# Half of the f16 casts of x move from ScalarE to VectorE, and GpSimd's x_lo runs three groups ahead of step 1's index instead of two

## The edit

Groups with an even number are cast by ScalarE as before, those with an odd number by VectorE, with a semaphore for each. VectorE's cast stands behind `residual` and ahead of `add_high(n-1, 1)`. GpSimd's lead AT_X_LO goes from AT_1 + 2 to AT_1 + 3, so that its iteration n ends with x_lo(n+20). Each engine now waits for the xin chunk at each of its casts.

```diff
-    AT_X_HI, AT_X_LO = AT_1 + 3, AT_1 + 2
+    AT_X_HI, AT_X_LO = AT_1 + 3, AT_1 + 3
...
-        xhi_ready = sem("xhi_ready")
+        xhi_even = sem("xhi_even")
+        xhi_odd = sem("xhi_odd")
...
# ScalarE
             def x_hi(n):
                 b, g = divmod(n, G)
                 k = g // CPC
-                if g % CPC == 0:
-                    act.wait_ge(xin_in[k % XS], 16 * (NCH // XS * b + k // XS + 1))
+                act.wait_ge(xin_in[k % XS], 16 * (NCH // XS * b + k // XS + 1))
                 wait_count(act, step1_done, n + 1 - XH)
                 nc.scalar.copy(xhi[:, n % XH, :, :].rearrange("p c j -> p (c j)"),
                                xin[:, k % XS, g % CPC * TPB:(g % CPC + 1) * TPB, :].rearrange("p c j -> p (c j)")
-                               ).then_inc(xhi_ready, 1)
+                               ).then_inc(xhi_even, 1)
...
-                if n + AT_X_HI < ALL:
+                if n + AT_X_HI < ALL and (n + AT_X_HI) % 2 == 0:
                     x_hi(n + AT_X_HI)
...
# VectorE
+            def x_hi(n):
+                b, g = divmod(n, G)
+                k = g // CPC
+                dve.wait_ge(xin_in[k % XS], 16 * (NCH // XS * b + k // XS + 1))
+                wait_count(dve, step1_done, n + 1 - XH)
+                nc.vector.tensor_copy(
+                    xhi[:, n % XH, :, :].rearrange("p c j -> p (c j)"),
+                    xin[:, k % XS, g % CPC * TPB:(g % CPC + 1) * TPB, :].rearrange("p c j -> p (c j)")
+                ).then_inc(xhi_odd, 1)
...
                 if 0 <= n + AT_5 - 1 < ALL:
                     residual(n + AT_5 - 1)
+                if n + AT_X_HI < ALL and (n + AT_X_HI) % 2 == 1:
+                    x_hi(n + AT_X_HI)
                 if 0 <= n - 1 < ALL:
                     add_high(n - 1, 1)
...
# GpSimd
             def x_lo(n):
                 g = n % G
-                pool.wait_ge(xhi_ready, n + 1)
+                pool.wait_ge(xhi_odd if n % 2 else xhi_even, n // 2 + 1)
```

More of the change, by code:

```diff
@@ L329, in _ @@
             nc.scalar.copy(h32xh[:], h32[:]).then_inc(h32x_ready, 1)
-            for n in range(XH):
+            for n in range(0, XH, 2):
                 x_hi(n)
@@ L333, in _ @@
                 f1_hi(n)
-                x_hi(n + XH)
+                if n % 2 == 0:
+                    x_hi(n + XH)
             act.wait_ge(consts_in, 16 * (2 + CA))
@@ L410, in residual @@
                                                ALU.mult, ALU.add).then_inc(y_ready, 1)
+            for n in range(1, XH, 2):
+                x_hi(n)
             for n in range(CONSTS_AT):
                 f1_lo(n)
+                if n % 2 == 1:
+                    x_hi(n + XH)
             dve.wait_ge(wT_hi, 1)
```

## The program it belongs to

```python
f1 = jnp.einsum('bchw,wk->bchk', x, H)
f2 = jnp.einsum('bchw,hk->bckw', f1, H)
f3 = v[:, None, None, :, :] * f2[None]                       # v: (2, 64, 64)
f4 = jnp.einsum('poc,pbchw->pbohw', W, f3)                   # W: (2, 256, 256)
f5 = jnp.sign(f4) * jnp.maximum(jnp.abs(f4) - T[:, None, None, :, :], 0.0)
f6 = f5.sum(axis=0)
f7 = jnp.einsum('bchw,wk->bchk', f6, H) / n                  # n = 64
f8 = jnp.einsum('bchw,hk->bckw', f7, H) / n
return f8 + x
```

## Baseline

| what | value |
|---|---|
| median of 3 runs | 2503.91 us (2503.27 to 2505.43) |
| profiled execution: its own time / span in the profile | 2505.37 us / 2503.6 us |
| granted TensorE clock, whole span | 0.992 of full speed |
| busy ScalarE (ACT) | 2379.4 us, 95% |
| busy TensorE (PE) | 2345.0 us, 94% |
| busy VectorE (DVE) | 2173.8 us, 87% |
| busy GpSimd (POOL) | 2080.1 us, 83% |
| cast of x on ACT (L295), 512 times | 318.6 us, 623 ns each |
| x_lo on POOL (L446), 512 times | 594.4 us, 1162 ns each |

### One profiled run, no edit

One profiled execution on the slowest core, in us unless ns is written; L12 is line 12 of the kernel. 1 busy time (PEld: TensorE's weight loads), 2 busy tenths in 40 slices (PEclk: granted clock), 3 DMA queues, 4 the chain that ended last, 5 costly groups with the idle time before them and its releaser, 6 DMA issues.

```text
span 2503.6 us, 54169 instructions
## 1 busy us (share of the span) xinstructions
PE 2345.0 (94%) x19465; PEld 1396.3 (56%) x19465; DVE 2173.8 (87%) x4098; ACT 2379.4 (95%) x5127; POOL 2080.1 (83%) x2052
## 2 busy tenths in 40 slices
PE   6999999999999999999999999999999999999995
PEld 4455555555555555555555555555555555555553
DVE  5789888888888888888888888888888888888885
ACT  7999999999999999999999999999999999999983
POOL 6988888888888888888888888888888888888862
PEclk8999999999999999999999999999999999999998
DMA  5255555555555555555555555555555555555546
GB/s 140 77 168 158 173 166 164 176 157 175 165 165 175 158 175 163 167 173 158 176 162 168 171 159 177 160 169 170 160 177 159 171 168 161 177 158 173 144 118 176
DMA packets 800312, 407.01 MB, mean 163 GB/s; under 512 B 12464, under 2 KB 800048, under 8 KB 800048
## 3 DMA queue, kind: packets, MB, share of 16 engines
q1 hardware_dynamic: 800048, 403.56, 54.6%
HBM read 269.29 MB, written 134.22 MB: 161 GB/s over the span
## 4 chain that ended last, share of the span: by engine, by line
POOL 33%; PE 25%; ACT 17%; DVE 16%; issue 8%; DMA 0%; SPq 0%; ACTq 0%
POOL f L454 12%; POOL xlo L446 11%; POOL f6lo L471 10%; DVE f7lo L399 7%; PE ps L203 6%; ACT over L318 6%; ACT under L320 5%; DVE over L386 5%; PE ps L242 5%; PE ps L231 5%; PE ps L228 5%; PE ps L229 5%; ACT ps L317 4%; DVE over L393 4%; POOL f6hi L464 1%
## 5 line engine op out<-in xcount | busy, mean ns | idle before, releaser
L454 POOL TENSOR_TENSOR f<-over,under 128x512 f32<-128x512 f32 x512 | 652.1, 1274 | 368.7 <-DVE over L393 368.7
L228 PE MATMUL ps<-wTlo,f2hi 128*128 128x512 f16 x2048 | 776.6, 379 | 8.7 <-DVE f2lo L378 8.6
L229 PE MATMUL ps<-wThi,f2hi 128*128 128x512 f16 x2048 | 776.6, 379 | 0.0
L386 DVE SCALAR_TENSOR_TENSOR over<-ps,vt,over 128x256 f32<-128x256 f32 x1024 | 495.0, 483 | 279.6 <-ACT under L320 259.4
L231 PE MATMUL ps<-wThi,f2lo 128*128 128x512 f16 x2048 | 609.6, 379 | 0.0
L446 POOL TENSOR_TENSOR xlo<-xin,xhi 128x512 f16<-128x512 f32 x512 | 594.4, 1162 | 10.8 <-ACT xhi L295 10.8
L471 POOL TENSOR_TENSOR f6lo<-f,f6hi 128x512 f16<-128x512 f32 x512 | 594.4, 1161 | 0.1
L320 ACT ACTIVATE under<-ps,neg_vt 128x256 f32<-128x256 f32 x1024 | 583.2, 570 | 0.0
L318 ACT ACTIVATE over<-ps,neg_vt,vt 128x256 f32<-128x256 f32 x1024 | 576.3, 563 | 0.0
L317 ACT ACTIVATE ps<-ps,vt 128x256 f32<-128x256 f32 x1024 | 463.6, 453 | 73.9 <-PE ps L231 57.5
L393 DVE SCALAR_TENSOR_TENSOR over<-ps,neg_vt,over 128x256 f32<-128x256 f32 x1024 | 486.3, 475 | 0.7
(11 more groups left out here) (33 smaller groups left out, 3635.9 us busy)
## 6 DMA issues: line engine op xcount, KB each, us to landing
xin<-in_x_dram SPq DMA_DIRECT2D x256, 512.0 KB, 4.3
xy<-in_x_dram SPq DMA_DIRECT2D x256, 512.0 KB, 6.4
out_dram<-xy SPq DMA_DIRECT2D x256, 512.0 KB, 5.4
under<-in_W_dram SPq DMA_DIRECT2D x2, 256.0 KB, 3.0
h<-in_h_outer_dram SPq DMA_DIRECT2D x1, 64.0 KB, 1.7
ident<-in_eye_dram SPq DMA_DIRECT2D x1, 64.0 KB, 5.5
h<-in_h_inner_dram SPq DMA_DIRECT2D x1, 64.0 KB, 4.0
h32q<-in_h_outer_dram SPq DMA_DIRECT2D x4, 16.0 KB, 3.1
```

What stands on the lines that cost most here:

```text
L228: nc.tensor.matmul(bank, f2hi[:, n % 2, k, half, :], wTlo[:, half, :], start=(half == 0), stop=False)
L229: nc.tensor.matmul(bank, f2hi[:, n % 2, k, half, :], wThi[:, half, :], start=False, stop=False)
L386: nc.vector.scalar_tensor_tensor(over[:, n % FR, k, :], ps[:, S3[r % 4], 0:C], vt[:, 1, 0, at:at + 1], over[:, n % FR, k, :], ALU.max, ALU ...
L454: nc.gpsimd.tensor_tensor(f6[:, n % 2, :, :].rearrange("i k o -> i (k o)"), over[:, n % FR, :, :].rearrange("i k o -> i (k o)"), under[:, ...
```

## Measured

Slower: a run takes 7.7% more time than it did.

The kernel after takes 2696.54 us (median of 4 runs, 2695.81 to 2697.72) against 2503.92 us before: 1.077 times as long, interval 1.075 to 1.0787. That is 193 us slower, where 104 us faster was forecast. The profiled execution has a span of 2694.7 us and a granted TensorE clock of 0.994.

A forecast was written before the change was run, and what follows sets the result against it. The prediction held a ring through x_lo and ScalarE to bound the 4.74 us group; with engine needs of 4.36 to 4.57 it expected 4.54, 0.20 less over some 510 groups, 104 us: 2400 us, range 2350 to 2450.

The forecast's parts named there:

- the price of VectorE's cast of x: VectorE, odd groups: 0.30 to 0.60 us a cast, 0.15 to 0.30 on average, raising its need from 4.27 to 4.42-4.57.
- the ring through x_lo: Loop through all engines via GpSimd: 9.50 us for two groups, 4.75 each; the lead spreads it to about 3.2.
- ScalarE's own need: ScalarE in the steady loop: hardly waits, so needs some 4.66 us of the 4.74 us group before the change.
- The cast frees ScalarE: ScalarE: moving every second cast takes off 0.52 us in odd groups, 0.26 on average, so 4.66 falls to 4.40.
- the 4.36 that the prediction had: TensorE's need in us a group: the 4.74 us period less its 0.38 us wait for xlo.
- Averages of odd and even groups: ScalarE and VectorE loads alternate between groups; it averages out only in part, giving 4.54 us a group.
- The named other side: Alternation not averaging plus copy disputing SBUF with GpSimd: 4.95 and 4.70 us groups, 4.83 average, 2545 us; slower 0.07.

## Afterwards

### Why the prediction was wrong

**The main cause.** The step that failed is the price of VectorE's cast of x, 0.30 to 0.60 us, and its place in the sum, half of it in every group. Undisturbed the cast does cost that: 0.42 us long, 0.34 us between starts. But in the loop it takes 1.43 us, 1.36 between starts, because it starts just after GpSimd has begun x_lo (1.16 us) and stands still until that ends. The prediction's sum had nothing for such a wait. Moved to a place where x_lo is in its last 0.1 us and GpSimd will then wait, the same instruction takes 0.42 us and the kernel 2399.1 us instead of 2696.5. In a form with one input from PSUM, at the old place and begun in the same hundredth as x_lo, it takes 0.68 us, and the kernel 2520.0 us.

**Why the length counts in full.** The cast stands on a ring of two groups: cast, the threshold's add_high and f7_lo on VectorE, steps 4 and 3 on TensorE, the threshold on ScalarE, then VectorE's work up to the next odd cast. Two groups take 10.31 us in the kernel as changed and 9.55 with the form that reads PSUM, and the difference of 0.76 us is that of the casts between starts, 1.36 and 0.60. So the ring is 8.95 us plus the cast. TensorE is seen waiting on it, 1.4 us for f7_lo in every second group.

**What the wait and the place each cost.** Splitting the casts costs 292 us, from 2404.5 us with the further lead alone to 2696.5. By the ring, an undelayed cast of 0.34 us between starts would give 9.29 us for two groups, so the wait of 1.36 - 0.34 = 1.02 us costs 1.02 / 2 x some 510 groups = 260 us of these. This is an estimate; no run has the short cast at the old place. It leaves about 30 us for the place with a short cast. With one of 0.60 us between starts the place costs 112 us, measured: 2520.0 us ahead of add_high, 2407.8 behind f7_lo.

**The hardware in it.** The Trainium skill, "SBUF — State Buffer", section "Who interferes with whom", says that VectorE has one pair of SBUF ports of its own and shares a second with GpSimd, that a copy or cast in a 2-port mode takes both, and that whichever instruction issues first keeps the shared pair while the other "fully blocks". The traces agree: the cast ends 0.28 us after x_lo's end when it started 0.01 us behind its start, and 0.29 us after it when it started 0.14 us behind. When the cast began 0.06 us ahead of x_lo, the cast took 0.42 us and x_lo 1.36 instead of 1.16. The form with one input from SBUF and one from PSUM isn't held up, as that section says too. That the port is the mechanism rests on the page; the traces show the wait and which form has it.

**The further lead ends the ring through x_lo: right, and worth more than reckoned.** With the lead alone TensorE's wait for x_lo is gone and the kernel takes 2404.5 us, 101 us less. The prediction held that ScalarE hardly waits and needs 4.66 us a group; with the lead alone it runs at 4.54. The step at fault was to take ScalarE's own need as the period less its recorded waits. A wait is recorded only from the end of one instruction to the start of the next, and instructions of an unbroken row start some 0.1 us before the last has ended, so a row with waits in it is credited with less idle time than it has. The starts show it. From ScalarE's f7_hi cast (L326) to the next L317 it is 0.74 us in the mean before and 0.53 in the median with the lead alone. Those 0.2 us of a group were waiting for step 3:

```profile
1203.15 0.63 ACT L326 CAST f7hi<-ps 128x512 f16<-128x512 f32 x1
1203.96 0.45 ACT L317 ACTIVATE ps<-ps,vt 128x256 f32<-128x256 f32 x1 [0.18 <-PE ps L231]
```

**The cast frees ScalarE: right, and worth little.** With the cast at the better place ScalarE is no longer the bound, but TensorE is, at 4.53 us a group (2100 / 464), and not at the 4.36 that the prediction had. It had taken off the wait of the weight loads for x_lo, 0.38 us a group, while earlier matmuls were still running for part of it. The matmuls themselves sat idle before step 1 for only 93.3 / 443 = 0.21 us a group, in the kernel before, 200 to 2300 us:

```profile
L203 PE MATMUL ps<-h32xh,xhi 128*128 128x128 f16 x1772 | 250.0, 222 | 93.3 <-POOL xlo L446 76.7
```

That leaves 4.74 - 0.21 = 4.53, what was measured. So the split brings at best 5 us over the lead alone (2399.1 against 2404.5, with intervals of the ratios that overlap).

**Averages of odd and even groups: wrong in size.** The prediction let VectorE's cast count half in every group, held that the unevenness averages out in part, and came to 4.54 us a group, no more than the busiest engine's average need. On the ring of two groups the whole cast counts for every two groups, while VectorE waits for ScalarE twice in each even group, 0.3 us a time. In the form that reads PSUM the cast cost 0.60 us between starts. By averages VectorE then needs 4.27 + 0.30 = 4.57 us a group, and with the cast ahead of add_high the kernel took 4.77.

**The named other side.** The prediction did name a dispute over SBUF with GpSimd, with a chance of 0.07 for slower and a time of 2545 us. It priced that as a slight lengthening of the groups. It should have asked which GpSimd instruction runs at the cast's moment: GpSimd's operations are 0.6 to 1.3 us long, so a wait for one of them is up to three times the cast itself. The forecast of 2400 us is by luck the time of the kernel with the cast moved, whose bound is TensorE at 4.53 us a group; in the kernel as it was changed that sum lacked 1.0 us a cast. Its last steps are also off by a few us (0.20 us for some 510 groups is 102 us, not 104, and 4.83 us a group gives some 2550 us, not 2545); nothing hangs on that.

### What to carry to other kernels

Before work goes to VectorE beside a busy GpSimd, look at the form of the instruction: a copy or cast from SBUF to SBUF, the quickest when alone (0.42 us here), may wait for GpSimd's whole running instruction, while a slower form with a PSUM operand (0.68 us) did not in any of 220 casts. Put such a cast where GpSimd is known to be waiting, best just ahead of the operation that it waits for.

In a balanced pipeline, ask on which ring a new instruction stands before its average load is added up; behind the operation that feeds another engine it was nearly free, ahead of it it cost its whole length for every two groups. And undo the parts of a change one by one: this one held a gain of 4% and a loss of 12%, and the whole gain came from the one-digit change of the lead.

### What the runs showed of the hardware that was not expected

- The wait for GpSimd is not shown as idle time of VectorE or as a wait on anything. It is inside the duration of the cast: 1.434 us in the median in the kernel after and 0.417 in the one with the cast moved. One operation with two usual durations in one trace is the sign to look for.
- It has the same tail however long the wait was: 0.28 to 0.29 us from the end of x_lo to the end of the cast, with the lead of three and with the lead of two.
- x_lo wasn't lengthened by a cast that came while it ran: 1.16 us in the mean in the kernels before and after. The price was paid by the one that came second, and that could be GpSimd: where the cast began 0.06 us ahead of x_lo, x_lo took 1.36 us.
- At 0.01 us behind x_lo, the cast met nearly the longest wait possible. Both engines count their way from the same add_low (3.45 us on GpSimd, 3.46 on VectorE in the timeline), so the meeting repeats in every odd group. In 203 of the 204 odd groups between 200 and 2300 us the cast lost it. In the one at 230.27 us it won: the cast took 0.42 us, x_lo 1.44, and VectorE's next instruction started after 0.34 us instead of 1.36. So a few hundredths of a microsecond decided who paid. What the kernel would take with a cast that is always slightly ahead was not tried.
